# Idle products on TensorE around two statistics products, and an early power on GpSimd, in an attention kernel on 8 cores

## Chip, cores and metric

One Trainium2 chip, all 8 cores. Each core computes one of the 8 images of the batch, with no communication between cores. The metric is the device time of the slowest core, in microseconds. Before the change it is 525.33 us, the median of 3 runs (525.23 to 526.61).

## What is computed

x has 8 images of 32 x 32 positions (1024 tokens) with 768 channels, in float32. Each image is normalised in 32 groups of channels, goes through attention with 12 heads of 64 channels and rotary factors on q and k, and is added to itself:

```python
def _gn(v, G=32, eps=1e-5):
    g = v.reshape(B_, H_, W_, G, C_ // G)
    m = jnp.mean(g, axis=(1, 2, 4), keepdims=True)
    s = jnp.var(g, axis=(1, 2, 4), keepdims=True)
    return ((g - m) / jnp.sqrt(s + eps)).reshape(v.shape)

qkv = x_normalised @ qkv_w + qkv_b
q, k = rope(q), rope(k)
attn = softmax((q * SCALE) @ k.T)
x = x + (attn @ v) @ proj_w + proj_b
```

## The kernel before

**Layout and precision.** Channels lie on the 128 partitions, six tiles of 1024 tokens each (`CT` = 6). Every product is made from numbers split into a high part (rounded to fp32r) and a low part (the rest, fp32r too), in three products: high x high, high x low, low x high. So one projection of one half of the tokens (512) has 3 x 6 = 18 products of 128x128 by 128x512 (`PROD`), and q, k and v of the first pair of heads have 36 each, both halves together.

**The opening, which the change touches.** SyncE's queue loads the six tiles of x into `att` (L393), then the first w of q (L394), k and v (L396), the biases and the rotary factors (L397 to L401).

- GpSimd sets constants: `ident`, `group` (the block matrix that averages within a group) and `minus_half` (L481 to L495), six steps on the semaphore `pool_setup`, for which VectorE (L874) and TensorE wait. It then clears the pads of `kb` and `qb` (L498 to L503), and waits at L561 for `gvar`.
- VectorE sets `ones` and a block of ones in `vs` (L871 to L873), copies `ident` (L875), and then takes the statistics of each tile of x as it lands (L881, L882) and aggregates them into `mv` (L884).
- TensorE multiplies the mean by `group` (L1124, first pass); VectorE makes `neg_mean` and the second moment `gdev` from it (L886 to L890); TensorE multiplies that by `group` (L1124, second pass); VectorE adds epsilon: `gvar` (L893).
- GpSimd makes rstd = gvar ^ -0.5 with one 128x1 power (L562, semaphore `gn_pool`). ScalarE and VectorE use it as a scale of the weights.
- ScalarE (L692 to L703) makes the high part of tile 0 of x (`xn_hi`, L689) as soon as `neg_mean` is there, waits for rstd, makes the high part of q's w (`w_hi`, L596), then xn_hi of tile 1, k's w_hi, xn_hi of tiles 2 to 5, and v's.
- VectorE (L894 to L899) makes the low parts in the order: `xn_lo` of tile 0 (L791), q's `w_lo` (L798), xn_lo of tiles 1 to 5, k's w_lo, v's w_lo. Then it negates half of `sin2` (L903), splits q's next w, and applies the rotary factors to q and k.
- TensorE runs q's 36 products, tile by tile, in the order w_hi x xn_hi, w_hi x xn_lo, w_lo x xn_hi, each for both halves (L1126 to L1135, printed as L1001, where the product is made), then k's and v's; then q's of the next pair, with the first products for the row maxima between (L1106).
- SyncE rotates q and k by copies within SBUF (L352), spreads them over the operands of the scores (L366), and loads the next w (L340) when VectorE is through with the last.

Each engine works its instructions in order. The bank `by[:, 0]` of PSUM takes the results of the two statistics products; `by[:, 1]` is not used before the row maxima.

**After the opening** the six pairs of heads run in an order written out by hand (`X_PLAN`, `Y_PLAN`): in each of 32 steps per pair TensorE makes scores, a share of the next pair's projections, products for row maxima and sums, and the products with v; ScalarE the exponentials, VectorE low parts and maxima, GpSimd the sums. The output projection ends the kernel. None of it is changed.

Of the kernel before, what the change touches and what calls it, by code (L numbers as in the profile page):

```python
# [13 lines left out]
D = C // H  # L14
P = 128
CT = C // P
# [154 lines left out]
W_AT = {j: n for n, j in enumerate(W_ORDER)}  # L171
W_BUF = {"q": 0, "k": 1, "v": 0}

POOL_SETUP, DVE_SETUP = 6, 6


def build(nc, xT, wqkv, bqkv, ropeT, wp, bp, out):
    fp32, f32r = mybir.dt.float32, mybir.dt.float32r
    ALU, ACT, AX = mybir.AluOpType, mybir.ActivationFunctionType, mybir.AxisListType
# [10 lines left out]
    with ExitStack() as ctx:  # L190
        def sb(name, shape, dt=fp32):
            return ctx.enter_context(nc.sbuf_tensor(name, shape, dt))

        def ps(name, shape):
            return ctx.enter_context(nc.psum_tensor(name, shape, fp32))

        def sem(name):
            return ctx.enter_context(nc.semaphore(name))
# [19 lines left out]
        vs = [sb(f"vs{h}", [P, KT, 3 * D], f32r) for h in range(2)]  # L218
# [15 lines left out]
        ones, group = sb("ones", [P, P], f32r), sb("group", [P, P])  # L234
        stats, mv = sb("stats", [P, 2 * CT, 6]), sb("mv", [P, 2])
        neg_mean, gdev, gvar, rstd = sb("neg_mean", [P, 1]), sb("gdev", [P, 2]), sb("gvar", [P, 1]), sb("rstd", [P, 1])
        minus_half = sb("minus_half", [P, 1])
# [31 lines left out]
        bx, by = ps("bx", [P, Q]), ps("by", [P, 2, Q])  # L269
# [16 lines left out]
        dve_setup, pool_setup = sem("dve_setup"), sem("pool_setup")  # L286
        x_load = [sem(f"x_load{t}") for t in range(CT)]
# [3 lines left out]
        gn_dve, gn_pe, gn_pool = sem("gn_dve"), sem("gn_pe"), sem("gn_pool")  # L291
# [187 lines left out]
        def _(pool):  # L479
            g = nc.gpsimd  # L480
            g.memset(ident[:], 0.0).then_inc(pool_setup, 1)  # L481
            g.memset(group[:], 1.0 / GROUP_P).then_inc(pool_setup, 1)
            g.memset(minus_half[:], -0.5).then_inc(pool_setup, 1)
            pool.wait_ge(pool_setup, 3)
            g.affine_select(out=ident[:], in_=ident[:], compare_op=ALU.not_equal, fill=1.0, base=0,
                            pattern=[[-1, P]], channel_multiplier=1).then_inc(pool_setup, 1)

# [1 line left out]
            g.affine_select(out=gv, in_=gv, compare_op=ALU.is_ge, fill=0.0, base=0,  # L489
                            pattern=[[-GROUP_P, P // GROUP_P], [0, GROUP_P]],  # L490
                            channel_multiplier=1).then_inc(pool_setup, 1)
            pool.wait_ge(pool_setup, 5)
            g.affine_select(out=gv, in_=gv, compare_op=ALU.is_ge, fill=0.0, base=GROUP_P - 1,
                            pattern=[[GROUP_P, P // GROUP_P], [0, GROUP_P]],
                            channel_multiplier=-1).then_inc(pool_setup, 1)  # L495
# [49 lines left out]
            def normalise(unit):  # L545
                n, _, cut = sum_chain(unit)
                part = slice(unit // 2 % 2 * D, unit // 2 % 2 * D + D)

                pool.wait_ge(rb_load, n * 16 + 16)
                pool.wait_ge(u_free, unit + 1)  # L550
                for j in range(cut.stop // Q):
                    cols_j = slice(j * Q, j * Q + Q)
                    out_att = att[part, unit // UNITS, cols_j]
                    m = g.tensor_tensor(out_att, out_att, recip_b[part, cols_j], ALU.mult)
                m.then_inc(att_done, 1)
                if part.start:

                    pool.wait_ge(att_done, n + 1)
# [33 lines left out]
        def _(act):  # L592
# [57 lines left out]
            def minus_max_row(job):  # L650
                _, e, h, half = job
                bank, n_before = y_bank(job)
                act.wait_ge(y_done[bank], n_before + 1)
                a.copy(qb[h][D:D + 1, half * Q:half * Q + Q], by[D:D + 1, bank]).then_inc(y_free[bank], 1)  # L654
# [131 lines left out]
        def _(dve):  # L786
            v = nc.vector

            def x_lo(t):
                dve.wait_ge(xhi_done, t + 1)  # L790
                v.scalar_tensor_tensor(xn_lo[:, t * N:t * N + N], att[:, t, :], neg_mean[:], xn_hi[:, t * N:t * N + N],  # L791
                                       ALU.add, ALU.subtract).then_inc(xlo_done, 1)

            def split_w(o, e, raw_w, low):

                dve.wait_ge(whi_done, W_AT[o, e] + 1)
                high = w0_v_hi if (o, e) == ("v", 0) else w_hi[:, W_BUF[o] * C:W_BUF[o] * C + C]
                v.scalar_tensor_tensor(low, raw_w, rstd[:], high, ALU.mult, ALU.subtract).then_inc(wlo_done, 1)  # L798
# [65 lines left out]
            def out_part(job):  # L864
                c, half, _, _ = job
                dve.wait_ge(x_done, X_AT["out", *job] + 1)
                r = res[c][:, half * Q:half * Q + Q]
                dve.wait_ge(res_load[c], 16)
                v.scalar_tensor_tensor(r, bx[:], bias_p[:, c:c + 1], r, ALU.add, ALU.add).then_inc(x_free, 1)
# [21 lines left out]
                                   ALU.mult, ALU.add).then_inc(gn_dve, 1)  # L891
            dve.wait_ge(gn_pe, 2)
            v.tensor_scalar(gvar[:], by[:, 0, 2:3], EPS, None, ALU.add).then_inc(gn_dve, 1)  # L893
            x_lo(0)  # L894
            split_w("q", 0, w_raw[:], w_lo[:, 0:C])
            for t in range(1, CT):
# [29 lines left out]
            for p in range(PAIRS):  # L926
                e, nxt, turned_v = p + 1, p < LAST, transposes(p)
                splits = SPLIT_W if p else FIRST_SPLIT_W
                for i in range(TILES):
# [20 lines left out]
                    if p == LAST:  # L950
                        for t in ATT_SPLIT.get(i, ()):
                            if t == 2:

                                for h in range(2):
                                    for o in "qk":
                                        dve.wait_ge(set_load[h][o], PAIRS * SET[o])
                            att_low(t)
                        for job, _, end in OUT_PLAN[i]:
                            if end == 3 * (job[3] - job[2]):
                                out_part(job)  # L960
# [31 lines left out]
        def _(pe):  # L992
            t_ = nc.tensor
# [98 lines left out]
            def y_job(j):  # L1092

                bank, n_before = y_bank(j)
                if n_before:
                    pe.wait_ge(y_free[bank], n_before)
                if j[0] == "max":
                    _, e, h, half, i = j

                    early = (e, h, half) == (0, 0, 0)  # L1100
                    queries, keys = (hi["q"][0:D, :], hi["k"][0:D, :]) if early else (qa[h][:], ka[h][:])
                    if i == 0 and (half == 0 or (e, h) == (0, 0)):
                        for o in "qk":
                            pe.wait_ge(*((qkhi_done[o], e + 1) if early else (set_load[h][o], (e + 1) * SET[o])))
                    qt, kh = half * 4 + i // 2, i % 2
                    m = t_.matmul(by[:, bank], queries[:, qt * P:qt * P + P], keys[:, kh * Q:kh * Q + Q],  # L1106
                                  start=True, stop=True)
                elif j[0] == "row":
                    _, e, h, half = j
                    pe.wait_ge(negm_done, e * UNITS + 2 * h + half + 1)  # L1110
                    for i in range(4):
                        m = t_.matmul(by[:, bank, i * P:i * P + P], neg_m[:, i:i + 1].to_broadcast([P, P]),  # L1112
                                      ident_r[:], start=True, stop=True)
                else:
                    pe.wait_ge(sumlo_done, j[1] + 1)
                    t_.matmul(by[:, bank], ones[:], sum_hi[:], start=True, stop=False)
                    m = t_.matmul(by[:, bank], ones[:], sum_lo[:], start=False, stop=True)
                m.then_inc(y_done[bank], 1)


            pe.wait_ge(pool_setup, POOL_SETUP)
            for i, (src, ready) in enumerate(((mv[:, 0:1], 1), (gdev[:, 1:2], 4))):
                pe.wait_ge(gn_dve, ready)
                t_.matmul(by[:, 0, 2 * i:2 * i + 1], group[:], src, start=True, stop=True).then_inc(gn_pe, 1)  # L1124
            pe.wait_ge(dve_setup, DVE_SETUP - 2)
            for n, o in enumerate("qkv"):  # L1126
                for i in range(PROD):
                    t, kind = divmod(i, 3)
# [124 lines left out]
```

## Time and profile before

| | us |
|---|---|
| median of 3 runs | 525.33 (525.23 to 526.61) |
| the profiled execution | 525.46 |
| its span, slowest core (core 0) | 523.7 |
| spans of the 8 cores | 521.3 to 523.7 |
| TensorE busy | 475.9 (91%) |
| VectorE busy | 415.4 (79%) |
| GpSimd busy | 361.4 (69%) |
| ScalarE busy | 348.9 (67%) |

The profiled execution's own time is 1.8 us above its span, since the span goes from the first to the last instruction of one core. All times in views of the trace count from the start of a core's span. In the trace, PE is TensorE, PEld its loads of weights, DVE VectorE, ACT ScalarE, POOL GpSimd and SPq the issue of a DMA from SyncE's queue; PEclk is the granted clock of TensorE as a share of 2.4 GHz.

### The profile page before, as it was taken

How to read it: one execution, taken by the hardware profiler on the slowest of the kernel's cores; microseconds unless marked ns; L12 is line 12 of the kernel's file. 1: busy time of each engine (PE TensorE's matmuls, PEld its weight loads, DVE VectorE, ACT ScalarE, POOL GpSimd, SP SyncE). 2: the span in 40 equal slices, each digit the busy share in tenths (PEclk: the TensorE clock that was granted, in tenths of full speed). 3: DMA queues.
4: the chain of work that ended last, by engine and by line, in shares of the span. 5: the costliest groups of instructions: out<-in, count | busy, mean ns of one | idle time of the engine just before them, and what ended most of it. 6: DMA issues, size and time to landing. Idle time of an engine off the chain costs nothing.

```text
span 523.7 us, 7024 instructions; the slowest of 8 cores (521.3 to 523.7 us)
## 1 busy us (share of the span) xinstructions
PE 475.9 (91%) x2086; PEld 368.4 (70%) x2086; DVE 415.4 (79%) x625; ACT 348.9 (67%) x606; POOL 361.4 (69%) x271
## 2 busy tenths in 40 slices
PE   0399999998999999999899999999999866999997
PEld 0288578665787777887678877778877644878785
DVE  4666478998887978879787889897798799674765
ACT  0341368878787688868777787878778885554630
POOL 5100038997759898878998599996989997635610
PEclk9999999999999999999999999999999999999999
DMA  8725820331621433413506224252245456100006
GB/s 196 216 55 133 191 75 31 74 69 41 152 68 33 121 82 79 100 45 92 121 22 152 72 70 104 60 122 80 55 88 123 127 134 201 62 1 1 21 12 240
DMA packets 24229, 48.72 MB, mean 93 GB/s; under 512 B 9344, under 2 KB 9344, under 8 KB 24192
## 3 DMA queue, kind: packets, MB, share of 16 engines
q1 hardware_dynamic: 24192, 48.28, 36.1%
q8 instruction: 17, 0.28, 0.2%
q14 instruction: 20, 0.16, 0.1%
HBM read 19.80 MB, written 3.19 MB: 44 GB/s over the span
## 4 chain that ended last, share of the span: by engine, by line
PE 64%; DVE 13%; issue 8%; ACT 8%; DMA 3%; POOL 2%; SPq 1%; ACTq 0%; DVEq 0%; POOLq 0%
PE bx L1001 15%; PE bx L1019 7%; PE by L1106 6%; PE u L1082 6%; PE st L1063 6%; PE st L1064 5%; PE u L1076 5%; PE st L1001 4%; DVE maxes L830 4%; DVE p_lo L809 3%; DMA att<-xT 2%; ACT st L617 2%; DVE raw_k L815 2%; PE st L1019 2%; PE by L1112 2%
## 5 line engine op out<-in xcount | busy, mean ns | idle before, releaser
L616 ACT ACTIVATE p_hi<-st 128x512 fp32r<-128x512 f32 x192 | 115.0, 599 | 78.9 <-PE st L1064 77.4
L809 DVE TENSOR_TENSOR p_lo<-st,p_hi 128x512 fp32r<-128x512 f32 x192 | 130.5, 683 | 22.1 <-ACT st L617 21.3
L830 DVE TENSOR_REDUCE maxes<-by 128x1 f32<-128x512 f32 x192 | 124.6, 682 | 23.8 <-PE by L1106 23.6
L530 POOL TENSOR_TENSOR acc<-acc,p_hi 128x512 f32<-128x512 f32 x92 | 127.1, 1403 | 20.2 <-ACT p_hi L616 14.9
L617 ACT ACTIVATE st<-st 128x512 f32<-128x512 f32 x192 | 114.4, 596 | 0.0
L525 POOL TENSOR_TENSOR acc<-p_hi 128x512 f32<-128x512 f32 x46 | 63.0, 1391 | 50.4 <-ACT p_hi L616 49.1
L1082 PE MATMUL u<-p_lo,vs 128*128 128x512 f32 x192 | 77.6, 404 | 6.3 <-DVE p_lo L809 4.7
L1076 PE MATMUL u<-p_hi,vs 128*128 128x512 f32 x192 | 77.2, 402 | 1.5 <-issue 1.4
L1063 PE MATMUL st<-qa,ka 128*128 128x512 f32 x192 | 75.8, 395 | 2.7 <-ACT qb L654 2.7
L1064 PE MATMUL st<-qb,kb 128*128 128x512 f32 x192 | 75.3, 392 | 0.0
L1106 PE MATMUL by<-ka,qa 128*128 128x512 f32 x184 | 64.7, 404 | 6.5 <-DVE maxes L830 5.9
L1001 PE MATMUL bx<-xn_hi,w_hi 128*128 128x512 f32 x174 | 68.5, 394 | 0.2 <-DVE w_lo L798 0.2
L1001 PE MATMUL bx<-xn_lo,w_hi 128*128 128x512 f32 x174 | 68.3, 392 | 0.0
L1001 PE MATMUL bx<-xn_hi,w_lo 128*128 128x512 f32 x174 | 68.2, 392 | 0.0
L1082 PEld LDWEIGHTS u<-p_lo,vs 128*128 128x128 f32 x192 | 36.3, 189 | 20.0 <-DVE p_lo L809 9.5
L1106 PEld LDWEIGHTS by<-ka,qa 128*128 128x128 f32 x184 | 34.5, 187 | 22.0 <-DVE maxes L830 14.5
L543 POOL TENSOR_TENSOR sum_lo<-acc_sum,sum_hi 128x512 fp32r<-128x512 f32 x23 | 30.7, 1333 | 21.3 <-ACT sum_hi L682 21.0
L1063 PEld LDWEIGHTS st<-qa,ka 128*128 128x128 f32 x192 | 36.1, 188 | 11.9 <-issue 4.9
L1076 PEld LDWEIGHTS u<-p_hi,vs 128*128 128x128 f32 x192 | 36.1, 188 | 9.6 <-issue 3.5
L1064 PEld LDWEIGHTS st<-qb,kb 128*128 128x128 f32 x192 | 36.1, 188 | 8.0
L1001 PEld LDWEIGHTS bx<-xn_hi,w_hi 128*128 128x128 f32 x174 | 32.7, 188 | 8.5 <-ACT raw_k L630 0.7
L1001 PEld LDWEIGHTS bx<-xn_hi,w_lo 128*128 128x128 f32 x174 | 32.7, 188 | 7.2
(211 smaller groups left out, 797.7 us busy)
## 6 DMA issues: line engine op xcount, KB each, us to landing
w_raw<-wqkv SPq DMA_DIRECT2D x16, 384.0 KB, 3.3
ka<-k_hi SPq DMA_DIRECT2D x24, 256.0 KB, 4.6
att<-xT SPq DMA_DIRECT2D x6, 512.0 KB, 10.5
rot<-raw_q SPq DMA_DIRECT2D x48, 64.0 KB, 2.0
qa<-q_hi SPq DMA_DIRECT2D x12, 256.0 KB, 3.0
qb<-q_hi SPq DMA_DIRECT2D x12, 256.0 KB, 3.7
qa<-raw_q SPq DMA_DIRECT2D x12, 256.0 KB, 4.3
kb<-raw_k SPq DMA_DIRECT2D x12, 256.0 KB, 4.4
```

Of the source, the lines that this page charges most:

```text
L525: m = g.tensor_tensor(acc[:, j], p_hi[:, j], p_hi[:, 2 + j], ALU.add)
L530: m = g.tensor_tensor(acc[:, j], acc[:, j], p_hi[:, 2 * r + j], ALU.add)
L616: a.activation(p_hi[:, k], st[:, n % ST], ACT.Exp, scale=SCALE).then_inc(hi_done, 1)
L617: a.activation(st[:, n % ST], st[:, n % ST], ACT.Exp, scale=SCALE).then_inc(exp_done, 1)
L809: v.tensor_tensor(p_lo[:, n % (KT // 2)], st[:, n % ST], p_hi[:, i % KT], ALU.subtract).then_inc(lo_done, 1)
L830: v.tensor_reduce(maxes[:, i // 2, i % 2:i % 2 + 1], by[:, bank], AX.X, ALU.max, negate=True).then_inc(y_free[bank], 1)
L1001: return t_.matmul(bank, wt[:, t * P:t * P + P], xt[:, t * N + half * Q:t * N + half * Q + Q], start=i == 0, stop=i == PROD - 1)
L1063: t_.matmul(st[:, n % ST], ka[h][:, key], qa[h][:, qs], start=True, stop=False)
L1064: t_.matmul(st[:, n % ST], kb[h][:, key], qb[h][:, qs], start=False, stop=True).then_inc(st_done, 1)
L1076: t_.matmul(u1[:], vs[h][:, k, 0:2 * D], p_hi[:, k], start=k == 0, stop=k == KT - 1)
L1082: t_.matmul(u2[:], vs[h][:, k, D:3 * D], p_lo[:, n % (KT // 2)], start=k == 0, stop=k == KT - 1).then_inc(pv_done, 1)
L1106: m = t_.matmul(by[:, bank], queries[:, qt * P:qt * P + P], keys[:, kh * Q:kh * Q + Q], start=True, stop=True)
```

## The change

There are 18 idle products: `ones` by the block of ones in `vs`, into `by[:, 1]`, which nobody reads. Each is of the size of a real one, 128x128 by 128x512. Eight come after the fifth tile of x (tile 4) has landed and before the first statistics product, two after the first, eight after the second. TensorE's wait for VectorE's constants moves ahead of them. GpSimd fills `gvar` with 1.0 and raises it to -0.5 into `rstd` during the setup, where the results are overwritten later; its setup count goes from 6 to 8. VectorE waits for the rstd of the statistics (`gn_pool`) before its first low part of x.

```diff
-POOL_SETUP, DVE_SETUP = 6, 6
+POOL_SETUP, DVE_SETUP = 8, 6
+
+WARM_TILE, WARM_UP = CT - 2, (8, 2, 8)
...
             g.memset(minus_half[:], -0.5).then_inc(pool_setup, 1)
-            pool.wait_ge(pool_setup, 3)
+            g.memset(gvar[:], 1.0).then_inc(pool_setup, 1)
+            pool.wait_ge(pool_setup, 4)
+            g.tensor_tensor(rstd[:], gvar[:], minus_half[:], ALU.pow).then_inc(pool_setup, 1)
             g.affine_select(out=ident[:], in_=ident[:], compare_op=ALU.not_equal, fill=1.0, base=0,
...
-            pool.wait_ge(pool_setup, 5)
+            pool.wait_ge(pool_setup, 7)
...
             v.tensor_scalar(gvar[:], by[:, 0, 2:3], EPS, None, ALU.add).then_inc(gn_dve, 1)
+            dve.wait_ge(gn_pool, 1)
             x_lo(0)
...
+            def warm_up(count):
+                for _ in range(count):
+                    t_.matmul(by[:, 1], ones[:], vs[0][:, :, 2 * D:3 * D], start=True, stop=True)
+
             pe.wait_ge(pool_setup, POOL_SETUP)
+            pe.wait_ge(dve_setup, DVE_SETUP - 2)
+            pe.wait_ge(x_load[WARM_TILE], 16)
+            warm_up(WARM_UP[0])
             for i, (src, ready) in enumerate(((mv[:, 0:1], 1), (gdev[:, 1:2], 4))):
                 pe.wait_ge(gn_dve, ready)
                 t_.matmul(by[:, 0, 2 * i:2 * i + 1], group[:], src, start=True, stop=True).then_inc(gn_pe, 1)
-            pe.wait_ge(dve_setup, DVE_SETUP - 2)
+                warm_up(WARM_UP[1 + i])
```

## Rows read from the trace of the kernel before

**Rows 1.** Cores: span and mean granted TensorE clock.
```profile
core 0: 523.7 us, clock 1.000
core 6: 521.6 us, clock 0.993
```

**Rows 2.** Core 0, chain that ended last, 14 to 70 us: start, us, what.
```profile
20.73 1.49 POOL rstd L562
...
23.32 11.23 PE st L1001 x37
...
42.49 8.37 PE u L1001 x36
```

**Rows 3.** Core 0, timeline of PE: start, us, instruction, out<-in, count, idle before.
```profile
18.53 0.56 PE L1124 MATMUL by<-mv,group 128*128 128x1 f32 x2 [18.53 <-DVE mv L884]
19.79 0.59 PE L1124 MATMUL by<-gdev,group 128*128 128x1 f32 x2 [0.70 <-DVE gdev L890]
23.32 1.19 PE L1001 MATMUL st<-xn_hi,w_hi 128*128 128x512 f32 x2 [2.94 <-ACT w_hi L596]
24.31 1.05 PE L1001 MATMUL st<-xn_lo,w_hi 128*128 128x512 f32 x2
...
27.72 1.05 PE L1001 MATMUL st<-xn_hi,w_lo 128*128 128x512 f32 x2
28.58 0.73 PE L1001 MATMUL st<-xn_hi,w_hi 128*128 128x512 f32 x2
...
34.16 0.39 PE L1001 MATMUL st<-xn_hi,w_hi 128*128 128x512 f32 x1
```

**Rows 4.** Core 0, timeline of DVE.
```profile
7.97 0.69 DVE L881 BATCH_NORM_STATS2 stats<-att 128x6 f32<-128x512 f32 x1 [4.09 <-DMA att<-xT]
...
15.39 0.70 DVE L881 BATCH_NORM_STATS2 stats<-att 128x6 f32<-128x512 f32 x1 [0.96 <-DMA att<-xT]
...
20.50 1.28 DVE L791 SCALAR_TENSOR_TENSOR xn_lo<-att,neg_mean,xn_hi 128x1024 fp32r<-128x1024 f32 x1
23.21 1.02 DVE L798 SCALAR_TENSOR_TENSOR w_lo<-w_raw,rstd,w_hi 128x768 fp32r<-128x768 f32 x1 [1.43 <-ACT w_hi L596]
...
26.11 4.87 DVE L791 SCALAR_TENSOR_TENSOR xn_lo<-att,neg_mean,xn_hi 128x1024 fp32r<-128x1024 f32 x4 [0.58 <-ACT xn_hi L689]
```

**Rows 5.** Core 0, timeline of ACT.
```profile
22.24 0.93 ACT L596 ACTIVATE w_hi<-w_raw,rstd 128x768 fp32r<-128x768 f32 x1 [1.77 <-POOL rstd L562]
...
24.95 4.25 ACT L689 ACTIVATE xn_hi<-att,neg_mean 128x1024 fp32r<-128x1024 f32 x4
```

**Rows 6.** Core 0, timeline of POOL.
```profile
1.08 0.10 POOL L483 MEMSET minus_half<- 128x1 f32 x1
...
20.73 1.48 POOL L562 TENSOR_TENSOR rstd<-gvar,minus_half 128x1 f32<-128x1 f32 x1 [12.28 <-DVE gvar L893]
```

**Rows 7.** Core 0, L815 alone (ns min/median/max), then timelines beside POOL, 321 us.
```profile
L815 DVE TENSOR_TENSOR raw_k<-raw_k,recip_b x2: 692/692/692, 49.4 to 51.4; 128x512 f32<-128x512 f32 x2
...
321.24 2.53 DVE L815 TENSOR_TENSOR raw_k<-raw_k,rot 128x512 f32<-128x512 f32 x2
...
321.48 1.74 POOL L543 TENSOR_TENSOR sum_lo<-acc_sum,sum_hi 128x512 fp32r<-128x512 f32 x1
```

**Rows 8.** Timelines: three rows of core 6, the last of core 0.
```profile
16.47 0.56 PE L1124 MATMUL by<-mv,group 128*128 128x1 f32 x2 [16.47 <-DVE mv L884]
...
31.13 1.27 ACT L708 ACTIVATE raw_q<-st,bias 128x512 f32<-128x512 f32 x2 [3.16 <-PE st L1001]
...
64.11 0.47 PE L1001 MATMUL bx<-xn_hi,w_hi 128*128 128x512 f32 x1 [0.21 <-DVE w_lo L798]
...
67.40 0.47 PE L1001 MATMUL bx<-xn_hi,w_hi 128*128 128x512 f32 x1 [0.19 <-DVE w_lo L798]
```

**Rows 9.** Core 1, windows: busy us (count) by engine, PEclk, DMA share, GB/s.
```profile
420.00:426.00 6.00, 3.33 (x12) 1.91 (x11) 6.00 (x9) 4.98 (x9) 4.77 (x4) 0.99 0.61 184
426.00:432.00 6.00, 5.44 (x15) 4.33 (x15) 5.96 (x7) 4.02 (x8) 5.37 (x5) 0.50 0.15 38
```

## Prediction, made before the changed kernel ran

> **What bounds the kernel now.** I read the views in this order: the cores, the chain of waits, and then the timelines of TensorE, VectorE, ScalarE and GpSimd over the first 35 us, because the whole change lies there. Core 0 is the slowest, 523.7 us of span inside an execution of 525.46 us, 0.13 above the median of the runs [rows 1]. The 1.8 us around the span is not touched.
>
> The chain shows four things in a row [rows 2]: the power on GpSimd (1.49 us), a wide copy of w on ScalarE, the 36 products of q with one of k (11.23 us), and later the 36 products of v in 8.37 us. The last two are equal work: v's cost 0.2325 us each, q's about 0.30. The timeline of TensorE shows why [rows 3]. From 24.31 to 27.72 eight products start in 3.41 us, 0.427 us each: 512 columns at the lower level, 1.2 GHz. Later they come at 0.23, the level of 2.4 GHz. (The column of the granted clock reads 1.00 in every window before the end; in this first stretch only the pace tells the level.) Before q's first product at 23.32 TensorE had done only two small statistics products, at 18.53 and 19.79. So it begins cold, and stays low for about 5.3 us, up to about 28.6. q ends at 34.16, when k's first product starts.
>
> A faster TensorE would not collect all of that, as VectorE and ScalarE feed it: xn_lo starts at 26.11 for tile 2 and takes 4.87 us for four tiles, so one each 1.2 us [rows 4]. ScalarE's last four xn_hi start at 24.95 [rows 5]. Both follow rstd, which ends at 22.21 [rows 6].
>
> **The parts, in core 0's own time.**
>
> *Setup on GpSimd.* One more 128x1 memset, 0.10 us by its neighbour [rows 6], and an early power, between 0.1 us (that memset) and 1.5 us (the power of today). I take 1.5. It moves the setup count from 6 to 8, for which VectorE and TensorE wait, and GpSimd's memsets of kb and qb behind it. VectorE's cover is the 4.09 us in which it idles before its first tile at 7.97 [rows 4]; GpSimd's is 12.28 us of idling before the power [rows 6]. Cost nothing. If the cover went, the first statistics would slip one for one, but the tiles that set their end come later, at 15.39.
>
> *First eight idle products.* TensorE now waits for tile 4 of x, which has landed by 15.39 [rows 4], and for two constants set long before. Eight at 0.427 end at 18.8. The statistics product stands behind them in order and started at 18.53: late by 0.28 if all eight run low, by nothing if the clock rises among them. I take 0.1. No new DMA, and no queue of SP is passed.
>
> *Two idle products.* 0.46 to 0.85 us between 19.1 and 19.79, where TensorE waits for VectorE anyway: 0 to 0.15, I take 0.
>
> *Eight idle products after the second statistics product.* They start at about 20.4. At the high level they end at 20.4 + 8 x 0.23 = 22.2; at the low one at about 24.2, counted from 20.8. This is the term that decides.
>
> *The power.* Today it runs from 20.73 to 22.21, and VectorE's first xn_lo from 20.50 to 21.78 [rows 4, 6]. The trace doesn't show a power alone. Its lower end is 0.10 (memset), its upper 1.48. I take 0.43, the part of it behind the end of xn_lo, because these engines do hold each other up when both read two tiles: VectorE's add of raw and rot takes 0.69 us alone, while two beside GpSimd's subtraction take 2.53, and the subtraction 1.74 [rows 7]. The Trainium skill ("SBUF — State Buffer", section "SBUF: two separate sides") says that one port pair is an exclusive lock between GpSimd and a VectorE instruction with two SBUF inputs, held for the whole instruction; by it the power waited for xn_lo, as I take here, while the bare row would leave it at 1.48 and the sum at 523.8.
>
> With 0.43 rstd is there at 21.2, 1.05 earlier. The new wait holds VectorE's xn_lo of tile 0 from 20.50 to 21.2; behind it in VectorE's queue stand all low parts of w and x. ScalarE: w_hi from 21.2 to 22.1 instead of from 22.24 [rows 5], and all behind it 1.05 earlier. VectorE: xn_lo 21.2 to 22.4, w_lo to 23.4 (today it starts at 23.21), tile 1 to 24.7, tile 2 waits for ScalarE and starts at 25.06 instead of 26.11, ending at 26.3.
>
> *q's products.* The first starts at 22.25, as the idle ones are through. Tiles 0 and 1 wait for w_lo and xn_lo. From 26.4 on four products of tile 2 are left, then three tiles of six at 0.2325 (1.40 us, longer than VectorE's 1.2): 26.4 + 0.93 + 4.19 = 31.5. Before: 34.16. Gain 2.65 us; TensorE is the next bound.
>
> *Is it given back?* v's w_lo ends at about 31.8 instead of 32.8, so the load of q's next weights is only 1 us earlier and VectorE's rope starts relatively later by some 0.7 us. Core 6 shows such a case [rows 8]: ScalarE took its q at 31.13 (core 0 0.26 after its 34.16, about 34.4), and in the following pair's first product it is at 64.11 against 67.40. 3.29 us ahead, 3.29 kept. So I carry all of it.
>
> Sum: 525.46 - 2.65 = 522.8. The 0.1 for the first eight and the 0.13 between this execution and the median cancel.
>
> **The rivals.**
>
> *A, the forecast: clock up when q's products start, short power.* For: from 15.4 to 22.25 TensorE is hardly idle, 6.9 us, longer than the 5.3 us it needed in core 0. Against: two breaks at the statistics products.
>
> *B: on one of the late cores the clock rises late.* The slowest core counts, so one is enough. Core 1 shows that a loosely filled TensorE loses the level: 3.33 us busy of 6, and in the next 6 the granted clock is 0.50 [rows 9]. Then the last eight end at 24.2, q follows in 8.4 to 9.1 us: 32.6 to 33.3, gain 0.9 to 1.6, about 524.1. The Trainium skill ("TensorE: Matmul & The Clock Gate", section "A second HAM failure mode: psum-queue depth-cycling") tells of a kernel whose short idle moments between groups kept throwing the clock back; by it these breaks would do it and the time would be this case's.
>
> *C: a power costs 1.48 us by itself, and the early one saves nothing.* For: the row. Against: rows 7. Then only the clock is gained. Tile 2's xn_lo ends at 27.3: 27.45 + 0.93 + 4.19 = 32.6, gain 1.6: 523.8.
>
> *D: the gain is spent later,* at a DMA or the maxima behind k_hi, or on a core that has little to gain: 525.3. Core 6 has 14.66 us from its statistics product to the end of q, where the new path has 31.5 + 0.26 - 18.53 = 13.2, so gains 1.4 only [rows 8]; yet it would end at 520.2, below core 0's 521.1. Against D speaks rows 8.
>
> *E, slower: the idle products stay low and don't bring the clock up.* TensorE works in order, so q's first product waits until 24.2 instead of 23.32, and q takes its 10.84 us as today: 35.0, +0.9, about 526.4. It decides only from the point where the clock stays low for over 3.2 us behind 24.2 (24.2 + 8.37 + half of that = 34.16).
>
> **How the numbers follow.** A 0.50, B 0.27, C 0.10, D 0.07, E 0.06. Forecast 522.8 is A's. A's own bounds: a power of 0.1 us gives 0.3 more, a late first batch and some late products take up to 0.7: 522.4 to 523.5. The range reaches over B and C and a little below A for scatter: 521.9 to 524.4; it leaves out D and E. A measurement of this kernel can tell about 0.3%, 1.6 us: the line is at 523.75. Faster by more: A (0.50), half of C (0.05), the best quarter or so of B and a little of D (0.08): 0.63. Slower by over 0.3% means above 526.9, so E together with the 0.28 us of the first batch and some scatter: 0.04. Within: the rest, 0.33.
>
> **What would show it.** The rstd power near 0.4 us, with VectorE's first xn_lo after it and no overlap; an early power of 1 to 1.5 us in the setup. Idle products at 0.427 us first and 0.22 to 0.23 at the end of the third batch, w_hi's end at about 22.1 and the first real product directly behind; q's products at 0.23 from their first; k starting 12.9 to 13.0 us after the statistics product instead of 15.6. From 60 us on the same waits as before, about 2.7 us earlier. Wrong would be: idle products still at 0.427 when w_hi is ready (B, or E if q's own follow suit), a power that still takes 1.5 us (C), the lead gone at the next pair's first product (D).

## The result, and the profile after

| | before | changed |
|---|---|---|
| median | 525.39 us (8 runs, 524.87 to 527.54) | 523.95 us (8 runs, 522.24 to 559.43) |
| ratio | 1 | 0.9962, 95% interval 0.9949 to 0.9974 |
| profiled execution | 525.46 us | 524.28 us |
| spans of the cores in it | 521.3 to 523.7 us | 517.4 to 522.5 us |

The ratio is worth 2.0 us (1.4 to 2.7). One execution of the changed kernel, 559.43 us, and a few of the later kernels were disturbed over their whole length by a lower clock of TensorE and are in no comparison, here and below. Without it the median of the changed kernel is 523.62, which is 1.8 us below 525.39. The forecast was 522.8, with a range of 521.9 to 524.4.

The cores view of the changed kernel, to hold against [rows 1]:

```profile
core 0: 517.4 us, clock 0.997
...
core 4: 522.5 us, clock 0.990
```

Core 0, on which the forecast was worked out, fell by 6.3 us: 2.57 of it in the opening (below), 1.33 because its x landed earlier this time (statistics product at 17.20, not 18.53), and 2.4 at the end (from 67.40 [rows 8] to the end 456.3, now 453.9). The last two are not the change's: over the 16 cores of two profiles each, VectorE's `mv` was done at 17.27 before and 17.18 after, and the last stretch took 456.3 before and 455.8 after, both within the scatter from core to core. The slowest core is now core 4. A profile thus has to be read core by core here. Core 0 first, TensorE's timeline, against [rows 3] (start, us, instruction, out<-in, count, idle before):

```profile
13.65 3.75 PE L1128 MATMUL by<-vs,ones 128*128 128x512 f32 x8 [13.65 <-DMA att<-xT]
17.20 0.48 PE L1136 MATMUL by<-mv,group 128*128 128x1 f32 x2
17.53 1.20 PE L1128 MATMUL by<-vs,ones 128*128 128x512 f32 x2
18.53 0.43 PE L1136 MATMUL by<-gdev,group 128*128 128x1 f32 x2
18.82 2.18 PE L1128 MATMUL by<-vs,ones 128*128 128x512 f32 x8
20.99 0.70 PE L1006 MATMUL st<-xn_hi,w_hi 128*128 128x512 f32 x2
...
30.25 0.39 PE L1006 MATMUL st<-xn_hi,w_hi 128*128 128x512 f32 x1
```

The first eight idle products take 3.55 us to the statistics product, 0.44 each, the pace of 1.2 GHz. The last eight take 2.17 us to q's first product, 0.27 each, so nearly all at 2.4 GHz. q's 36 products take 9.26 us from 20.99 to k's start, against 10.84. From the statistics product to k's start it is 13.05 us, where the prediction said 12.9 to 13.0, and 15.6 before.

VectorE and GpSimd of the same core, against [rows 4, 6]:

```profile
19.00 0.16 DVE L897 TENSOR_SCALAR gvar<-by 128x1 f32<-128x1 f32 x1 [0.68 <-PE by L1136]
19.90 1.28 DVE L795 SCALAR_TENSOR_TENSOR xn_lo<-att,neg_mean,xn_hi 128x1024 fp32r<-128x1024 f32 x1 [0.75 <-POOL rstd L566]
```

```profile
1.29 0.56 POOL L488 TENSOR_TENSOR rstd<-gvar,minus_half 128x1 f32<-128x1 f32 x1
...
19.31 0.56 POOL L566 TENSOR_TENSOR rstd<-gvar,minus_half 128x1 f32<-128x1 f32 x1 [10.48 <-DVE gvar L897]
```

The power takes 0.56 us instead of 1.48, and xn_lo stands behind it. The early power takes 0.56 as well, so the very first one costs no more than a later one.

Nothing is given back on the way. From k's first product to the next pair's first product every one of the 96 cores of the twelve profiles of this study with an unchanged last pair takes 33.21 to 33.25 us (core 0: 30.25 to 63.48).

What lies beside core 0 are two effects. **Core 1** is rival B:

```profile
13.71 3.75 PE L1128 MATMUL by<-vs,ones 128*128 128x512 f32 x8 [13.71 <-DMA att<-xT]
18.32 0.59 PE L1136 MATMUL by<-mv,group 128*128 128x1 f32 x2 [0.87 <-DVE mv L888]
...
20.06 3.76 PE L1128 MATMUL by<-vs,ones 128*128 128x512 f32 x8
23.62 1.05 PE L1006 MATMUL st<-xn_hi,w_hi 128*128 128x512 f32 x2
```

Its last tile of x came late, TensorE stood 0.87 us before the statistics product, and the clock was still low in the last eight (0.445 each) and in q's first products. k starts 14.22 us after the statistics product instead of 13.05.

**Core 4**, the chain of waits:

```profile
2.87 12.51 DMA att<-xT
...
15.51 3.75 PE by L1128 x8
19.26 0.22 PE by L1136 x2
19.48 1.06 PE by L1128 x2
...
21.11 0.57 POOL rstd L566
```

Here tile 4 of x landed only at 15.5, and the eight idle products behind it are on the chain themselves. VectorE had `mv` by 18.38 (an aggregation of 0.48 us that starts at 17.90), and the statistics product started at 19.06: 0.68 us late, where 0.15 is usual before the change. So two lengths have to be told apart: how late the statistics product starts behind `mv`, and how long it is from there to k's first product (the **path**). Means over the 8 cores of each profile, us, in the order of the experiments below:

| kernel | late | path (lowest to highest core) | sum |
|---|---|---|---|
| before | 0.15 | 15.33 (14.40 to 15.73) | 15.48 |
| before, second profile | 0.15 | 15.02 (14.44 to 15.82) | 15.17 |
| changed | 0.34 | 13.08 (12.64 to 14.22) | 13.42 |
| changed, second profile | 0.57 | 12.85 (12.66 to 12.99) | 13.42 |
| idle products alone | 0.45 | 13.11 (12.65 to 14.08) | 13.56 |
| power and wait alone | 0.15 | 14.26 (13.48 to 15.01) | 14.41 |
| wait alone | 0.15 | 14.04 (13.55 to 14.86) | 14.19 |
| early power alone | 0.15 | 15.03 (14.38 to 15.93) | 15.18 |
| idle products tile by tile | 0.43 | 12.83 (12.66 to 13.12) | 13.26 |
| the same, second profile | 0.20 | 12.77 (12.64 to 12.89) | 12.97 |
| without the last eight | 0.49 | 13.62 (13.19 to 14.30) | 14.11 |
| without the first eight | 0.14 | 13.77 (13.12 to 14.25) | 13.91 |

The two profiles of before differ by 0.3, so less than that is not read from one profile. Before 15.33, changed 13.42: the opening gained 1.9 us. The ratio says 2.0.

### The profile page after: what moved, and what is told of

It reads as the page before. It is cut to its first block, busy times and chain, and to the rows that moved or that the text cites. A ratio compares the mean times of both kernels' runs of the same rounds, so it can differ in the third digit from the quotient of the medians.

```text
span 522.5 us, 7063 instructions; the slowest of 8 cores (517.4 to 522.5 us)
## 1 busy us (share of the span) xinstructions
PE 484.8 (93%) x2104; PEld 374.0 (72%) x2104; DVE 413.6 (79%) x625; ACT 348.8 (67%) x606; POOL 361.1 (69%) x273
## 4 chain that ended last, share of the span: by engine, by line
PE 62%; DVE 12%; ACT 9%; issue 8%; POOL 5%; DMA 3%; SPq 1%; ACTq 0%; DVEq 0%; POOLq 0%
PE bx L1006 14%; PE bx L1024 7%; PE by L1111 6%; PE u L1087 6%; PE st L1068 5%; PE u L1081 5%; PE st L1069 5%; DVE maxes L834 3%; PE st L1006 3%; DMA att<-xT 2%; ACT st L621 2%; DVE p_lo L813 2%; ACT p_hi L620 2%; PE by L1117 2%; PE st L1024 2%
## 5 line engine op out<-in xcount | busy, mean ns | idle before, releaser
L529 POOL TENSOR_TENSOR acc<-p_hi 128x512 f32<-128x512 f32 x46 | 64.5, 1424 | 48.8 <-ACT p_hi L620 47.6
```

The lines of the kernel that those rows point to most:

```text
L529: m = g.tensor_tensor(acc[:, j], p_hi[:, j], p_hi[:, 2 + j], ALU.add)
```

## The experiments

"The path" in the expectations is the one of the table.

### The idle products alone

From the changed kernel:

```diff
-POOL_SETUP, DVE_SETUP = 8, 6
+POOL_SETUP, DVE_SETUP = 6, 6
...
-            g.memset(gvar[:], 1.0).then_inc(pool_setup, 1)
-            pool.wait_ge(pool_setup, 4)
-            g.tensor_tensor(rstd[:], gvar[:], minus_half[:], ALU.pow).then_inc(pool_setup, 1)
+            pool.wait_ge(pool_setup, 3)
...
-            pool.wait_ge(pool_setup, 7)
+            pool.wait_ge(pool_setup, 5)
...
-            dve.wait_ge(gn_pool, 1)
```

> The 18 idle products alone, no early power, no new wait. What counts is the path from the statistics product to k's first product: before it takes 14.4 to 15.7 us over the eight cores (mean 15.3), with the whole change 12.6 to 14.2 (mean 13.1). Theory 1 (both parts count, the clock for more): the power stays at 1.48 us; with the clock up early q is held by VectorE's and ScalarE's parts, which start as late as before: path about 14.0, so 1.3 us of the 2.2 us. Rival (the clock is the whole gain): path 13.1. Rival (the clock gives nothing without the early rstd): path 15 or more. Time by theory 1: about 1 us below the kernel before.

Measured: 523.65 against 525.37 us, ratio 0.9966 (0.9951 to 0.998); path 13.11. The rival's number, not mine. The idle products alone give what the whole change gives. Why the wait adds so little, VectorE and GpSimd of core 1 show, where the power is short without any wait:

```profile
19.07 0.16 DVE L895 TENSOR_SCALAR gvar<-by 128x1 f32<-128x1 f32 x1 [0.47 <-PE by L1133]
19.36 1.28 DVE L793 SCALAR_TENSOR_TENSOR xn_lo<-att,neg_mean,xn_hi 128x1024 fp32r<-128x1024 f32 x1
```

```profile
19.39 0.56 POOL L564 TENSOR_TENSOR rstd<-gvar,minus_half 128x1 f32<-128x1 f32 x1 [10.95 <-DVE gvar L895]
```

With the clock up, the second statistics product answers earlier (0.47 us instead of 0.68 for gvar's wait), while xn_lo still waits for ScalarE's xn_hi, which ends at 19.33. So the power starts 0.02 to 0.03 us behind xn_lo, where it was 0.22 before, and takes 0.56 in six of eight cores. In cores 0 and 6 the statistics products were still slow (gvar's wait 0.68), the power started 0.22 behind xn_lo again and took 1.48. Core 0's path is 13.96, though its last eight idle products ended high; by this the wait is worth about 1 us in such a core (an estimate, against 12.65 to 12.99 in the six).

### The power and the wait, without the idle products; the wait alone; the early power alone

Without idle products, from the changed kernel:

```diff
-            pe.wait_ge(x_load[WARM_TILE], 16)
-            warm_up(WARM_UP[0])
...
-                warm_up(WARM_UP[1 + i])
```

> The early power and VectorE's wait alone, no idle products. Theory 1: the power takes 0.56 us as with the whole change, q's first product starts 0.9 us earlier, but at the lower level; the low stretch begins earlier by as much and lasts as long, so the path is about 14.4 to 14.6 (mean over cores), 0.8 below before. Rival (the early rstd is worth nothing while TensorE is slow): path 15.3. Time by theory 1: 0.5 to 1 us below the kernel before, by the rival no change.

The wait alone, from the kernel before:

```diff
             v.tensor_scalar(gvar[:], by[:, 0, 2:3], EPS, None, ALU.add).then_inc(gn_dve, 1)
+            dve.wait_ge(gn_pool, 1)
```

> VectorE's wait for rstd alone, no early power, no idle products. The power took 1.48 us beside VectorE's first low part of x and takes 0.56 us with both parts of the change. Theory 1 (the collision of the two engines makes the difference): 0.5 to 0.7 us here. Rival (the first power of a kernel is slow, and the early one pays for it): 1.4 us or more here, and then the wait makes the path longer than before, by 0.1 to 0.3 us.

The early power alone, from the kernel before:

```diff
-POOL_SETUP, DVE_SETUP = 6, 6
+POOL_SETUP, DVE_SETUP = 8, 6
...
-            pool.wait_ge(pool_setup, 3)
+            g.memset(gvar[:], 1.0).then_inc(pool_setup, 1)
+            pool.wait_ge(pool_setup, 4)
+            g.tensor_tensor(rstd[:], gvar[:], minus_half[:], ALU.pow).then_inc(pool_setup, 1)
...
-            pool.wait_ge(pool_setup, 5)
+            pool.wait_ge(pool_setup, 7)
```

> The early power alone, no wait of VectorE, no idle products. Theory 1 (collision): the power for rstd still ends about 0.4 us behind the end of VectorE's first low part of x and takes 1.4 to 1.5 us. Rival (slow first power): 0.5 to 0.6 us here, beside the low part. The early power itself: 0.5 to 1.5 us in the setup, without effect on anything later.

Measured: power and wait 524.4 us, ratio 0.9981 (0.997 to 0.9992), path 14.26; wait alone 524.92 us in one execution, path 14.04; early power alone 525.37 in one execution, path 15.03. Power and wait came out a little better than the 14.4 to 14.6 expected. The powers settle the question of C. With the wait alone, core 0, GpSimd and VectorE:

```profile
19.59 0.57 POOL L562 TENSOR_TENSOR rstd<-gvar,minus_half 128x1 f32<-128x1 f32 x1 [11.14 <-DVE gvar L893]
```

```profile
20.19 1.28 DVE L791 SCALAR_TENSOR_TENSOR xn_lo<-att,neg_mean,xn_hi 128x1024 fp32r<-128x1024 f32 x1 [0.76 <-POOL rstd L562]
```

With the early power alone, the same two engines:

```profile
1.29 0.57 POOL L486 TENSOR_TENSOR rstd<-gvar,minus_half 128x1 f32<-128x1 f32 x1
...
19.92 1.48 POOL L564 TENSOR_TENSOR rstd<-gvar,minus_half 128x1 f32<-128x1 f32 x1 [11.07 <-DVE gvar L895]
```

```profile
19.70 1.28 DVE L793 SCALAR_TENSOR_TENSOR xn_lo<-att,neg_mean,xn_hi 128x1024 fp32r<-128x1024 f32 x1
```

A power that has run before changes nothing (1.47 to 1.48 in all eight cores); having VectorE out of the way makes it 0.56 to 0.57 in all eight. The lines with the early power also show the form of it: started at 19.92 beside an xn_lo of 19.70 to 20.98, the power ends at 21.40, 0.42 behind xn_lo's end. That agrees with what the prediction took from the Trainium skill ("SBUF — State Buffer", section "SBUF: two separate sides"), that whichever of the two engines starts first holds the shared ports for its whole instruction. The idle products alone show a case that the drawn starts do not settle: in six cores, core 1 above among them, xn_lo is drawn 0.02 to 0.03 us ahead of the power, the two overlap, and neither is longer than usual (1.28 and 0.56). With 0.22 us between them the power is held up in every core.

The parts don't add. In the sums of the table idle products alone give 1.8, the wait alone 1.1, both 1.9.

### Only the first eight, only the last eight

```diff
-WARM_TILE, WARM_UP = CT - 2, (8, 2, 8)
+WARM_TILE, WARM_UP = CT - 2, (8, 2, 0)
```

> The changed kernel without the eight idle products behind the second statistics product (8, 2, 0). Theory 1: the first eight bring the clock up in most cores, but TensorE is then idle for some 2 us until w_hi; in a part of the cores the clock isn't up, or falls again, when q starts: path 12.7 to 13.1 in those where it stays, 14 or more in the others, mean 13.3 to 13.8. Rival (the last eight do nothing but delay): mean path as with them, 13.1, or shorter.

```diff
-WARM_TILE, WARM_UP = CT - 2, (8, 2, 8)
+WARM_TILE, WARM_UP = CT - 2, (0, 2, 8)
```

> The changed kernel without the first eight idle products (0, 2, 8). Theory 1: the clock is low in all cores when the last eight start, they take 3.4 us and end about 1.5 us behind w_hi; q's first product starts at 5.1 to 5.3 us after the statistics product instead of 3.4 to 4.1; the clock rises during them or soon after: path 13.5 to 14.8, mean about 14.1, still below the 15.3 of the kernel before. Rival (case E of the prediction: idle products at the low level only delay q): path 15.3 or more.

Without the last eight: 523.83 us in one execution, path 13.62. The clock was up and was lost again after TensorE had waited for w_hi. Core 0, TensorE's timeline, then its windows (stretch, us, busy time and count of PE, PEld, DVE, ACT, POOL, then granted clock, DMA share, GB/s):

```profile
21.84 0.69 PE L1006 MATMUL st<-xn_hi,w_hi 128*128 128x512 f32 x2 [2.03 <-ACT w_hi L600]
22.36 0.63 PE L1006 MATMUL st<-xn_lo,w_hi 128*128 128x512 f32 x2
23.02 1.22 PE L1006 MATMUL st<-xn_hi,w_lo 128*128 128x512 f32 x2
24.04 1.05 PE L1006 MATMUL st<-xn_hi,w_hi 128*128 128x512 f32 x2
```

```profile
23.00:26.00 3.00, 2.98 (x7) 2.40 (x8) 2.53 (x3) 3.00 (x4) 0.00 (x0) 0.50 0.01 5
26.50:29.00 2.50, 2.50 (x12) 2.06 (x11) 2.50 (x3) 2.05 (x3) 0.00 (x0) 1.00 0.00 0
```

q begins at 0.26 a product (two from 21.84 to 22.36), and from 23.02 on the products cost 0.51 and 0.43. The granted clock says so too, 0.50 from 23 to 26 us and 1.00 from 26.5 on, and the drop comes while the engine is busy again, 1.2 us after the end of its wait of 2.03 us. In seven of eight cores the clock had risen and falls again around q's beginning, in three of them (1, 5 and 6) so early that q's very first products are low. In core 4 it had not risen yet.

Without the first eight: 523.76 us in one execution, path 13.77. Core 3, TensorE:

```profile
16.23 0.56 PE L1136 MATMUL by<-mv,group 128*128 128x1 f32 x2 [16.23 <-DVE mv L888]
...
17.94 3.76 PE L1128 MATMUL by<-vs,ones 128*128 128x512 f32 x8
21.50 1.05 PE L1006 MATMUL st<-xn_hi,w_hi 128*128 128x512 f32 x2
22.35 1.00 PE L1006 MATMUL st<-xn_lo,w_hi 128*128 128x512 f32 x2
23.19 0.63 PE L1006 MATMUL st<-xn_hi,w_lo 128*128 128x512 f32 x2
```

This is how rival E begins: the last eight are low, and q's first product is held to 5.27 us after the statistics product (core 0 before: 4.79). But the clock then comes up, here after q's first four products and in others before the first, and the sum of 13.91 is still 1.4 below before. So E's first half is real, and its second half, a clock that stays low, was not seen in any core.

### Idle products tile by tile

If the first batch ends late where tile 5 is there early, and the clock is lost in cores that wait for tile 5 (core 1), then spreading the batch over the landings should mend both:

```diff
-WARM_TILE, WARM_UP = CT - 2, (8, 2, 8)
+WARM_TILES, WARM_UP = {CT - 3: 3, CT - 2: 4, CT - 1: 4}, (0, 2, 8)
...
-            pe.wait_ge(x_load[WARM_TILE], 16)
-            warm_up(WARM_UP[0])
+            for t, count in WARM_TILES.items():
+                pe.wait_ge(x_load[t], 16)
+                warm_up(count)
```

> The changed kernel with the first eight idle products spread over the tiles of x: 3 after tile 3, 4 after tile 4, 4 after tile 5. In the changed kernel two cores of eight reached the statistics product with the clock low and idle time before it, and their last eight idle products held q back: path from the statistics product to k's first product 13.3 and 14.2 us, against 12.6 to 13.05 in the others. Theory 1 (these cores had too little ahead of the statistics product): path 12.6 to 13.1 in all cores, mean 12.8 instead of 13.1, time 0 to 0.5 us lower. Rival (gaps between tiles undo it, or the third group delays the statistics product): some cores at 13.3 or more again, or a statistics product that starts later behind VectorE's aggregate than 0.14 us by 0.4 or more; time the same or 0.3 higher.

> The kernel of e6 (idle products spread over the last three tiles of x), beside the changed kernel on the same chip. Theory 1: mean path 12.8 again, none over 13.2, time 0.2 to 0.6 us below the changed kernel, which the interval may not tell apart. Rival (no better than the changed kernel): mean path 13.0 or more.

> The changed kernel, unchanged, for a second profile and more runs. Theory 1: most cores at a path of 12.6 to 13.1, some (one to three) at 13.3 to 14.3 because they have idle time ahead of a late statistics product; mean 12.9 to 13.2. Time 1.4 to 2.2 us below the kernel before. Rival (the two slow cores of the first profile were chance): all cores below 13.1.

Measured: 523.15 us, ratio 0.9953 (0.9935 to 0.997); again 522.39 us, 0.9948 (0.9934 to 0.9963), beside the changed kernel on the same chip, 523.28 us, 0.9959 (0.9947 to 0.9971). Of 16 cores none has a path above 13.12, where the changed kernel has 13.30 and 14.22 in cores 6 and 1 of its first profile and none above 12.99 in its second (there the rival's number came; a kernel with the same opening, the next section but one, has 13.70 in one core of eight, so such cores come now and then). Core 6 of the second profile had a gap before tile 5, and keeps its clock:

```profile
12.72 1.62 PE L1128 MATMUL by<-vs,ones 128*128 128x512 f32 x3 [12.72 <-DMA att<-xT]
15.17 3.78 PE L1128 MATMUL by<-vs,ones 128*128 128x512 f32 x8 [0.84 <-DMA att<-xT]
...
20.22 2.09 PE L1128 MATMUL by<-vs,ones 128*128 128x512 f32 x8
22.39 0.70 PE L1006 MATMUL st<-xn_hi,w_hi 128*128 128x512 f32 x2
```

The late start remains (0.43 and 0.20 on the mean), as four idle products still stand behind tile 5. It beats the kernel before clearly; against the changed kernel it has the better ratio in both tries, but the intervals overlap, so that it is better than the changed kernel is not shown.

### The kernel before, a second profile

> The kernel before, unchanged, for a second look at eight cores. The path from the statistics product to k's first product was 15.62 us in core 0 of the profile before, and 14.40 to 15.73 (mean 15.33) over its eight cores. Theory 1 (core 0 had one of the longest low stretches, so the forecast's term of 2.65 us was worked out from an untypical core): mean 15.0 to 15.4 again, with single cores from 14.4 to 15.9. Rival (15.6 is typical): mean 15.6 or more.

Measured: 524.57 us, path 15.02 on the mean, so that before stands at 15.2 over 16 cores. Core 0 of the first profile, with 15.62, was among the longer ones.

### Idle products in the last pair

What separates the slowest core from the rest lies also in the **tail**, from the next pair's first product to the end. In the twelve profiles 31 of 96 cores show a fall of the granted clock near 440 us; their tails take 457.2 us on the mean (456.2 to 458.7), those of the other 65 cores 455.7 (453.9 to 458.0), with and without the change alike. Core 4 of the changed kernel has one (windows; columns as above):

```profile
436.00:439.00 3.00, 2.08 (x8) 1.06 (x7) 3.00 (x3) 1.22 (x3) 2.22 (x2) 1.00 1.00 397
439.00:442.50 3.50, 1.74 (x5) 1.41 (x6) 3.47 (x6) 2.30 (x4) 1.79 (x2) 0.80 0.20 82
442.50:446.00 3.50, 3.50 (x13) 2.76 (x12) 1.53 (x4) 1.06 (x3) 1.82 (x2) 0.71 0.19 63
```

The clock goes to 0.80 and 0.71 behind a stretch in which TensorE was partly idle and the DMA engines were busy in all of it. So I filled the last pair's gaps with 26 idle products, each a 64x64 block of zeros by 512 columns of ones, added to a bank in use:

```diff
+FILL_STEPS, FILL = range(1, 15), 2
...
+                    if p == LAST and i in FILL_STEPS and i % KT:
+                        for _ in range(FILL):
+                            t_.matmul(u2[0:D, :], ident_r[0:D, D:P], vs[0][0:D, :, 2 * D:3 * D],
+                                      start=False, stop=False)
```

> The changed kernel plus two idle products in each of the steps 1 to 7 and 9 to 14 of the last pair: a 64x64 block of zeros by ones, added to the rows of u2 that are being summed (it adds zero). In all profiles so far the granted clock falls to 0.50 in some cores in the first 30 us of the last pair, where TensorE waits for VectorE; from the following pair's first product (65 us) to the end a core with a fall near 440 us takes 456.2 to 458.7 us, one without it 453.9 to 456.8 (mean 455.5). Theory 1 (these falls spread the cores and take back part of the gain in the slowest core): with the idle products few or no falls, that stretch 454 to 456 us in all cores, time 1 to 1.5 us below the changed kernel. Rival (the falls only mark phases in which TensorE waits anyway; the idle products add their own time, 26 x 0.23 = 6 us, where it doesn't wait): no change or up to 3 us slower.

Measured: 529.54 us, ratio 1.008 (1.0058 to 1.0102), some 4.2 us above the kernel before and 6 above the changed one, where the rival had at most 3. The tail takes 459.8 to 460.7 even in the three cores that keep their clock (2, 4 and 6), some 4.5 us more, so there the idle products were not free. In the other five the clock fell all the same, in two of them for over 20 us with TensorE fully busy; core 5:

```profile
420.00:425.00 5.00, 5.00 (x11) 2.49 (x10) 3.72 (x5) 3.66 (x7) 4.37 (x4) 0.50 0.48 166
425.00:433.00 8.00, 8.00 (x19) 4.52 (x19) 6.31 (x9) 4.70 (x9) 5.59 (x4) 0.50 0.43 131
433.00:440.00 7.00, 7.00 (x17) 4.52 (x16) 3.27 (x5) 2.80 (x5) 3.77 (x3) 0.50 0.01 1
```

The theory fell. What causes the falls in the tail, and whether the longer tails come from them or both from something else, stays open.

## Why the prediction was right, and where it missed

**What bounds the kernel** held: q's low stretch and the power were both on the chain, and both went.

**Setup, cost nothing:** held. The early power took 0.56, not 1.5; it is worth nothing either, since the rstd power is 1.48 behind it unless VectorE waits.

**First eight idle products, 0.1 us:** mis-sized. In core 0 it held (0.17 late against 0.15). Over 16 cores the start is 0.45 late against 0.15, so the term is 0.3 us. It hangs on tile 5. In 11 of the 16 cores VectorE did not wait for tile 5, had `mv` 2.9 us after the batch began, and the batch takes 3.55, so the start was 0.39 to 0.68 late; in the five that waited for tile 5 it was 0.05 to 0.17. The rows of core 0 before were of the first kind, and core 4 now has the same times (tile 4's statistics at 15.39, `mv` by 18.38): its statistics product came at 19.06, 0.53 behind the 18.53 of before. My bound of 0.28 missed that the batch starts 0.12 us behind VectorE's statistics (15.51) and takes 3.55 us up to the next product, not 3.42.

**Two idle products, nothing:** held. Between the statistics products it is 1.33 us in core 0, 1.26 before; with the clock up it is less (1.09 us in core 2), and in the two cores where it was low it is 1.45.

**Last eight, high or low, "the term that decides":** high in most cores, low or nearly so in two of the 16 (3.76 and 3.55 us). They are needed: without them the clock goes again. The Trainium skill ("TensorE: Matmul & The Clock Gate", section "What's actually happening") puts the low level as the default that activity releases; the openings agree (0.43 to 0.23 a product), the last pair with idle products does not, where core 5 ran 20 us at 0.50 with TensorE busy in all of it.

**Power 0.43, rstd 1.05 earlier:** 0.56, so 0.92 earlier, by the mechanism that was named. C is refuted. But the two gains were treated as if both needed their own edit: with the idle products in, the wait is redundant in six of eight cores, and I didn't see that a faster second statistics product would bring the power so near xn_lo's start that it is not held up.

**q's end, gain 2.65:** the mechanism held, the size did not, and this is the largest miss. It was taken against core 0's 15.62, while the mean of 16 cores is 15.2: 0.4 too much. With the 0.3 for the late start, 2.65 - 0.44 - 0.3 = 1.9, what the table has. The new path itself was right: 13.0 forecast, 12.97 measured over 16 cores.

**Given back, nothing:** held, 33.21 to 33.25 in every core.

**The number.** The forecast gain was 2.65 us; the ratio says 2.0 (1.4 to 2.7) and the medians 1.8, which is the opening's 1.9 within the interval. So the two mis-sized terms account for the miss. That the slowest of eight cores would collect much less than the others is not borne out. Over all compared executions of the changed kernel (two sets, of 7 and 6) the mean of the eight cores' spans was 519.8 and 519.6, against 521.8 to 522.1 in three sets of before, so some 2.2 less. The longest of the eight spans was on the mean 521.8 and 521.4, against 523.6 to 523.7, so 1.8 to 2.3 less. The slowest core stands 1.6 to 2.1 us above the mean with and without the change, for a late landing, a cold opening or a long tail.

**The rivals.** A came, smaller; B came in two cores of 16, in neither case the slowest; C and D are refuted; E's delay exists where the first eight are left out and in the same two cores (q's first product 5.30 and 5.12 us after the statistics product, in cores 1 and 6, against 4.79 before), and nowhere does it turn the sign.

## What to carry to other kernels

Cost a change of the opening on the mean over the cores, with the slowest core's excess kept apart: the profiled slowest core is slow partly by chance, and its own path overstates what an edit can win. Before adding two edits' gains, ask whether one changes the order on which the other acts: here a faster TensorE alone made the power short in most cores, and the ordering wait bought it a second time. Idle products had to reach up to the real work here, and whatever stands before a product on the chain can delay it when its trigger comes late; split by landing they do less harm.

## What the runs showed of the hardware that was not expected

- A 128x1 power on GpSimd takes 0.56 us, or 1.48 when a VectorE instruction with two SBUF inputs of 1024 columns starts 0.22 us before it; 0.02 to 0.03 us before it does not lengthen the power. The first one of the kernel takes no longer than later ones (0.56 at 1.29 us).
- The clock falls late: after a wait of 2.03 us TensorE ran 1.2 us at the high level, and dropped then, while busy.
- TensorE ran 20 us at a granted clock of 0.50 while busy in all of it (core 5 of the kernel with idle products in its last pair).
